# GpSimd issues a pair's two result DMAs only once both result DMAs of the pair ahead have landed

**Profile.** How to read it: one execution, slowest core, us unless ns; L and a number is a source line. 1 busy time by engine, 2 the same in 40 slices (tenths; PEclk the granted TensorE clock), 3 DMA queues, 4 the chain that set the end, 5 groups by cost and what they waited for, 6 DMA issues and landing times.

```text
span 347.5 us, 6770 instructions
## 1 busy us (share of the span) xinstructions
PE 275.6 (79%) x1697; PEld 215.0 (62%) x1698; DVE 248.4 (71%) x790; ACT 197.4 (57%) x413; POOL 215.7 (62%) x227
## 2 busy tenths in 40 slices
PE   0686699998969869967949635799999999999700
PEld 0233357674736538556735322599999999999700
DVE  2069989999889999896824557066666666666794
ACT  3546468887867667736745222176666666766300
POOL 5205246447767768787787677426666666666680
PEclk9999579999989998967977955799999999999955
DMA  7920000001110011100111113323333333333785
GB/s 271 429 64 1 1 0 2 30 4 46 39 38 31 32 38 46 40 31 31 56 38 61 62 48 108 93 61 92 94 90 89 91 91 86 83 100 87 262 275 209
DMA packets 22406, 29.08 MB, mean 84 GB/s; under 512 B 4317, under 2 KB 15583, under 8 KB 22128
## 3 DMA queue, kind: packets, MB, share of 16 engines
q1 hardware_dynamic: 14832, 13.45, 13.4%
q0 software_dynamic: 4352, 8.47, 7.4%
q10 hardware_dynamic: 3200, 6.90, 5.3%
HBM read 15.09 MB, written 12.14 MB: 78 GB/s over the span
## 4 chain that ended last, share of the span: by engine, by line
issue 28%; DVE 25%; POOL 18%; PE 6%; DMA 5%; SPq 3%; DVEq 1%; ACT 1%; POOLq 1%
POOL res_d L441 11%; POOL rows_d L416 4%; DVE st L825 4%; DVE rden L886 2%; DVE den L876 2%; DVE num L880 2%; DMA o_all<-res_d 2%; DVE xm L930 2%; PE p_f L726 2%; DVE mv L832 2%; PE p_up L799 1%; DMA rows_d<-rows,pos 1%; DVE spots L974 1%; POOL rs L365 1%; DMA res_d<-yo,result_row 1%
## 5 line engine op out<-in xcount | busy, mean ns | idle before, releaser
L441 POOL DMA_INDIRECT res_d<-yo,result_row x72 | 71.0, 985 | 41.3 <-issue 29.6
L416 POOL DMA_INDIRECT rows_d<-rows,pos x64 | 67.4, 1053 | 22.6 <-issue 22.0
L799 PE MATMUL p_up<-xgT,w_up 128*128 128x128 f32 x576 | 71.7, 279 | 0.0
L799 PEld LDWEIGHTS p_up<-xgT,w_up 128*128 128x128 f32 x576 | 68.7, 196 | 0.0
L1056 DVE SCALAR_TENSOR_TENSOR gate_h<-th,p_up 128x512 f32<-128x512 f32 x36 | 24.7, 687 | 41.8 <-ACT th L603 41.8
L618 ACT ACTIVATE w_up<-w_exp 128x512 f32 x72 | 41.3, 622 | 12.2 <-issue 11.4
L714 PE MATMUL p_up<-ysum,w_sb 128*128 128x512 f32 x64 | 36.5, 679 | 3.5 <-POOL ysum L395 3.5
L603 ACT ACTIVATE th<-p_up 128x512 f32<-128x512 f32 x36 | 21.5, 597 | 29.4 <-PE p_up L799 29.4
L726 PEld LDWEIGHTS p_f<-wfv_half,kk 128*128 128x128 f32 x256 | 34.3, 210 | 5.2 <-issue 4.9
L726 PE MATMUL p_f<-wfv_half,kk 128*128 128x128 f32 x256 | 35.1, 294 | 0.0
L886 DVE RECIPROCAL rden<-den 128x512 f32<-128x512 f32 x8 | 26.7, 3344 | 0.0
(11 more groups left out here) (153 smaller groups left out, 551.9 us busy)
## 6 DMA issues: line engine op xcount, KB each, us to landing
xg<-rows_d SPq DMA_DIRECT2D x72, 65.0 KB
o_all<-res_d SPq DMA_DIRECT2D x16, 256.0 KB, 5.5
w_exp<-experts ACTq DMA_DIRECT2D x1, 3072.0 KB, 17.4
x_all<-x SPq DMA_DIRECT2D x10, 256.0 KB, 2.3
out<-x_all ACTq DMA_DIRECT2D x8, 256.0 KB, 2.4
x_all<-x SPq DMA_DIRECT2D x1, 1536.0 KB, 17.2
res_d<-yo,result_row POOLq DMA_INDIRECT x72
rows_d<-rows,pos POOLq DMA_INDIRECT x64, 2.3
```

The lines of the kernel that those rows point to most:

```text
L416: pool.indirect_dma_start(out=rows_d[:, :], out_offset=bass.IndirectOffsetOnAxis(ap=row, axis=0), in_=rows_of[is_last(c)][:, t, k, :], in_ ...
L441: pool.indirect_dma_start(out=res_d[:, :], out_offset=bass.IndirectOffsetOnAxis(ap=row, axis=0), in_=yo[u][:, n, :], in_offset=None, bound ...
L799: mm = pe.matmul(p_up[u % 2][:, n, h * P:(h + 1) * P], w_up[u % 2][:, n, h * P:(h + 1) * P], xgT[u % 2][:, n, :], start=True, stop=True)
```

**Old kernel.**

- time, median of 3 runs: 349.06 us (345.42 to 349.38)
- the profiled execution's own time: 349.64 us
- its span: 347.5 us
- granted TensorE clock, mean: 0.888
- busy share: PE, DVE, ACT, POOL: 79%, 71%, 57%, 62%
- stretch 258 to 281 us: busy PE, DVE, ACT, POOL: 23.00, 15.53, 15.95, 15.26 us
- the same stretch: granted clock, DMA share: 1.00, 0.33
- result DMAs of L441: x72, first start 231.0, last start 334.6 us
- GpSimd's last three adds (L249): 335.56 us, 3.72 us long

**Reference program.**

```python
def _L0_ffn_ref(x, w12, w3, gate_w):
    scores = jnp.einsum('btd,ed->bte', x, gate_w)
    topk_scores, topk_idx = jax.lax.top_k(scores, TOP_K)
    topk_probs = jax.nn.softmax(topk_scores, axis=-1)
    total_probs = jnp.sum(jax.nn.one_hot(topk_idx, E, dtype=topk_probs.dtype) * topk_probs[..., None], axis=-2)
    h12 = jnp.einsum('btd,ehd->bteh', x, w12)
    h1, h2 = (h12[..., :H], h12[..., H:])
    hidden = jax.nn.silu(h1) * h2
    expert_out = jnp.einsum('bteh,edh->bted', hidden, w3)
    y = jnp.sum(total_probs[..., None] * expert_out, axis=-2)
    return y

def reference(...):
    x = L0_attn_x
    x = x + _L0_attn_ref(_layernorm(x, axis=-1), ...)
    x = x + _L0_ffn_ref(_layernorm(x, axis=-1), L0_ffn_w12, L0_ffn_w3, L0_ffn_gate_w)
    return x
```

**Modification.** In `scatter`, from the second pair on, GpSimd waits for both result DMAs of the pair ahead of it (each adds 16 to its buffer's semaphore, so 32 a round) before it issues its own two. The first round of six pairs is written out ahead of the loop, so that the first pair can go without the wait.

```diff
@@ -436,6 +436,9 @@
             def scatter(q, r, u):
 
                 after(pool, "yo_ready", q + 1)
+
+                if not isinstance(q, int) or q > 0:
+                    pool.wait_ge(S[f"scattered{(u - 1) % BUFS}"], (r + 1 if u else r) * 32)
                 for n in range(2):
                     row = result_row[u][:, n:n + 1]
                     pool.indirect_dma_start(
@@ -443,7 +446,7 @@
                         in_=yo[u][:, n, :], in_offset=None, bounds_check=q + RESULTS, oob_is_err=False)\
                         .then_inc(S[f"scattered{u}"], 16)
 
-            rounds(pool, [(scatter, 0)], 0)
+            rounds(pool, [(scatter, 0)], 1)
```

**Predicted.** GpSimd's result DMAs, one pair under way at a time, were to bound the kernel: 35 periods of 4.6 us from 231.0 us reach 392.0, plus 2.25, 3.72 and 3.5 us, then 2.1 us outside the span: 404 us, range 386 to 438.

**Outcome.** The kernel now needs 17.9% more time.

| | before | after |
|---|---|---|
| time, median | 349.36 us | 410.77 us |
| ratio, 95% interval | | 1.179 (1.173 to 1.185) |
| profiled execution: time, span | 349.64, 347.5 us | 412.31, 410.2 us |
| first and last start of a result DMA | 231.0, 334.6 us | 231.9, 398.6 us |
| busy share: PE, DVE, ACT, POOL | 79%, 71%, 57%, 62% | 68%, 61%, 49%, 52% |

The ratio and its interval compare the fast executions of the two kernels alone, so it is not quite the quotient of the medians (1.176); one of the ten executions of the kernel before took 449.6 us.

A forecast was written before the change was run, and what follows sets the result against it.

The forecast's parts named there:

- What set the pace before: Expert stage before the change: TensorE, busy 23.00 of 23.00 us, sets 2.90 us a pair; GpSimd has little to spare.
- The period: Time per pair of result DMAs with the wait: 1.28 + 2.9 + 0.42 = 4.6 us, for 35 periods.
- The landing: From the start of a pair's second result DMA to its landing: 2.9 us, taken between 2.3 and 4.04 us.
- The way back: On GpSimd, from a pair's landing to the next pair's issue: 0.42 us, less than the 0.65 us seen before.
- The way to no slowdown: Result DMAs land within about 1.2 us of the second one's start; time stays 349 us; chance within 2% 0.02.
- the step: Claim that no slowdown needs a landing within about 1.2 us, while no row has one below 2.3 us.
- upper bound: Some 438 us, if result DMAs land after 3.9 us or TensorE at a lower clock needs more than the period.
- The end: After the last pair starts at 392.0 us: DMAs 2.25 us, GpSimd's adds 3.72, VectorE's last add and store some 3.5.
- the 3.5 us: At the kernel's end, VectorE's last add and the store were put at some 3.5 us.
- A lower clock for a TensorE with gaps: In the expert stage, TensorE busy only 2.9 of 4.6 us might get a lower clock and exceed the period: some 438 us.

**Why the prediction was right.**

**The cause.** The change makes a pair's result DMAs wait for the landing of the pair ahead, and nothing else was there to pay for: with the wait taken out and the rest of the change kept, the kernel took 349.71 us (ratio 1.003), and with the same wait for the pair two back 351.99 us, against 410.77 us with the change and 349.36 us before. The main cause of the 61 us is therefore the round trip of one pair between its issue and the next one's, at 4.34 us a pair instead of 2.90 us; 32 such periods, up to the last used pair, are 46 us. The rest follows from the same wait: some 8 us are landings and issues longer than the steady ones on the way there, which nothing hides any more, and 8.6 us stand at the end, where the last three pairs, idle ones that write nothing, wait for each other's landings too.

**What set the pace before.** The prediction put it to TensorE at 2.90 us a pair, with GpSimd close behind. The traces bear this out: TensorE is busy for 23.00 of 23 us in the steady stretch before, and again with the wait taken out. GpSimd could go a little faster. When one of its second DMAs started 0.6 us late in the kernel before (1.88 us behind the first instead of 1.28), it made up for it: the next two pairs are 2.64 us apart (304.12 to 306.76 us).

```profile
302.84 0.98 POOL L441 DMA_INDIRECT res_d<-yo,result_row  x1 [0.91 <-issue]
304.12 0.97 POOL L441 DMA_INDIRECT res_d<-yo,result_row  x1 [0.30 <-issue]
305.40 0.97 POOL L441 DMA_INDIRECT res_d<-yo,result_row  x1 [0.30 <-issue]
306.76 0.97 POOL L441 DMA_INDIRECT res_d<-yo,result_row  x1 [0.39 <-issue]
```

The pace of 2.90 us and the period of 4.34 us explain why a wait is free or dear here: one that lets the next pair start within 2.90 us of the pair's own start costs nothing, one that lets it start only after 4.34 us costs the difference.

**The period.** The prediction summed 1.28 us between the two DMAs' starts, 2.9 us to the landing and 0.42 us back to the next issue, 4.6 us in all. Measured in the steady part were 1.28, some 2.25 and 0.76 to 0.83 us, mostly 4.34 in all. Two terms were off in opposite ways. The landing was taken between the 2.3 us of the dispatch DMAs (GpSimd's indirect DMAs of the first layer) and the 4.04 us of the last used pair; the former was the right twin, and the latter was measured beside a read-back. The way back was taken as less than the 0.65 us that GpSimd had idled between pairs, and no row has 0.42 us for it. It is longer: after a wait that blocks, 0.71 us of issue time and a little more pass until the DMA starts. Its twin was among the prediction's own numbers, the 0.78 us from the end of yo to GpSimd's next start in the kernel before.

Of a DMA issued by GpSimd, the Trainium skill (DMA: Bandwidth & Descriptors, "Anatomy of one DMA — SWDGE (gpsimd) path") states about 2.0 us plus the bytes over 436 GB/s, and says that most of the 2.0 us is the receipt of the last write in the target memory. For the 64 KB of one result DMA that makes an estimate of 2.15 us; the trace has 2.25 us, so it agrees with the sum. It agrees with the share of the bytes as well. With the read-back held back until all pairs had landed, the last three pairs, which moved 0.00 MB, landed 2.08 to 2.09 us after the start of their second DMA, and the used pairs ahead of them 2.23 to 2.27 us (the six DMAs of the last three of these moved 0.39 MB). That is some 0.16 us for the bytes, where the estimate by the Trainium skill's figure is 0.15 us. What the Trainium skill says of the receipt is not borne out for the idle pairs: they write no row and still take over 2 us, so there it is not the receipt of written rows that fills the time. Of the 2.25 us, 0.97 us are GpSimd's own instruction.

**The way to no slowdown.** The prediction asked for a landing within about 1.2 us and saw none below 2.3 us. With the way back at 0.77 us the bound is tighter, 2.90 - 1.28 - 0.77 = 0.85 us. The shortest landing of a result DMA after the change was 2.1 us, far above either bound, so the step held.

**Stretched landings.** The prediction had long landings only in its upper bound. They came on top of the steady period: from the first pair to the last it takes 165.5 us, where 35 periods of 4.34 us would be 151.9. Some 10 us of that rest are from landings of 6.13, 6.26, 3.38 and 2.77 us and a slow issue, during and right behind the read-back of the results. With the read-back held back until all pairs had landed, the way from the first result DMA to the last took 10.3 us less. The other 3.5 us came well ahead of any read-back, mostly from landings of 3.55 and 3.97 us and a second DMA that started 0.6 us late; their cause stays open. Here the sum of the prediction was low by 4.5 us: 161 us for 35 periods, against 165.5.

The same page of the Trainium skill ("Queues, rings and completion order") says that each DMA engine takes turns between the queues that have work for it. The trace agrees with a result DMA sharing the engines with SyncE's reads: at a DMA share of 0.74 to 0.84 it took over 6 us, and at 0.09 it took 2.25 us. Which part of the way grows, the engines' turns or the memory's answer, no run here tells.

**The end.** The prediction let the idle pairs, the last three, wait too, and GpSimd's adds and the last store follow them. That is how it went: the chain of the change runs through the landings of the idle pairs and then GpSimd's adds. With the wait left out for the three idle pairs the kernel took 400.54 us, about 10 us less. The stretch from the start of the last pair to the end was put at 9.5 us and was 12.8 us, because VectorE's last add and the store took 6.9 us behind GpSimd's adds and not 3.5. No row has the 3.5 us: in the kernel before, too, the span went on for 4.3 us after the last store had been issued (343.24 to 347.5 us), and after the change for 4.7 us (405.5 to 410.2).

**The rest of the upper bound.** A lower clock for a TensorE with gaps did not come in the steady part: at 15.42 us busy of 20, it was granted 1.00, the upper of its two levels. From 320 to 360 us the mean lay between the levels, at 0.91 to 0.92, with GpSimd's period unchanged at 4.34 us there, apart from the landing of 3.97 us and the late second DMA. The same pair's second DMA was late by as much in the kernel before (302.84 us), at a granted clock of 1.00. So the lower clock cost nothing that can be seen here.

**The total.** 404 us were predicted, and 410.77 us measured. The steady period was 0.26 us too long in the sum (9 us over 35), which hid most of the 13.5 us that the stretched landings and slow issues added; the end was 3.3 us short. The mechanism and its order of size held; the fit of the total owes something to luck, as errors cancel in it.

**What to carry to other kernels.**

In a steady loop like this one, a wait for the landing of the step ahead costs, at each step, what the round trip exceeds the period by. It costs next to nothing if it is for one step further back, as long as the landing is over by then: here 61 us for the pair just ahead, and 2 to 3 us for the pair two back. Price the round trip from a DMA of the same engine and kind in a quiet stretch, add 0.7 to 0.8 us from the landing to the next DMA of GpSimd, and price separately the landings that fall beside a bulk transfer. Look also at iterations that do no useful work: as soon as they wait like the others, they hold up what stands behind them on the same engine.

**What was not expected of the hardware.**

- An indirect DMA whose rows are all out of bounds lands hardly sooner than one that writes 64 KB: with no read-back beside them, the three idle pairs landed after 2.08 to 2.09 us and the used pairs ahead of them after 2.23 to 2.27 us.
- Beside or right behind the read-back GpSimd's own instruction for an indirect DMA took up to 1.50 us instead of 0.97; with the read-back held back, no one of the 72 took more than 0.98 us.
- One used pair well ahead of any read-back had a landing of 3.97 us (second DMA at 330.02 us). The same pair was followed by idle times of GpSimd of 3.88 and 4.01 us in two other kernels, the one without the wait for the idle pairs and the one with the read-back held back. Its cause was not tried.
- Two pairs further on, the second DMA started 1.87 to 1.88 us behind the first instead of 1.28 us, in the kernel before and in every variant. Its cause was not tried either.
